# Interleaving the pieces of the last x chunk in a two-layer graph network kernel

## The diff under test

The three pieces go through TensorE and ScalarE interleaved: the second piece is transposed and copied while the first is in its third ReLU, the third piece while the second is between its second and third layer, and the second piece's fourth layer comes after the third piece's first layer. The third layer of the pieces is written to bank 4 (VectorE's scratch for chunks before) instead of bank 0, which the transposes use. VectorE makes the y1 rows of the first piece ahead of the last piece's sum, those of the second inside the carry, those of the third right after it, and the joint row's square root and scale come last, where before the y1 rows of all pieces stood between the joint row's sum of squares and its scaling. ScalarE's `deviate(LAST - 1)` comes after the second piece's copies.

```diff
+        h3_end = bank[4]
             def turn_x(c, v, s, t0, pairs):
                 need(pe, a_xT, c * 2 + v)
-                need(pe, a_h3, c * 2 + (v if c is LAST else 0))
+                need(pe, a_h3, c * 2)
-            def mlp_3(c, v, pairs=PAIRS):
+            def mlp_3(c, v, pairs=PAIRS, o=h3_ps):
+                if v == 0 and pairs is ENDS:
+                    need(pe, v_xc, LAST)
                 for g in range(2):
-                    ins = pe.matmul(h3_ps[:, 0:n], ...
+                    ins = pe.matmul(o[:, 0:n], ...
+            mlp_T_end(0)
             for j in range(NE):
-                mlp_T_end(j)
                 mlp_1(LAST, j, ENDS)
+                if j > 1:
+                    mlp_4_end(j - 1)
                 mlp_2(LAST, j, ENDS)
-                mlp_3(LAST, j, ENDS)
-                mlp_4_end(j)
+                if j == 1:
+                    mlp_T_end(2)
+                mlp_3(LAST, j, ENDS, h3_end)
+                if j == 0:
+                    mlp_T_end(1)
+                    mlp_4_end(0)
+            mlp_4_end(NE - 1)
             carry(1)
...
+            x_T(LAST, 0, ENDS)
+            deviate(LAST - 2)
+            square_x(LAST - 1)
+            keep_x_end(0)
             for j in range(NE):
-                x_T(LAST, j, ENDS)
-                if j == 0:
-                    deviate(LAST - 2)
-                    square_x(LAST - 1)
-                keep_x_end(j)
                 relu_1(LAST, j, ENDS)
                 relu_2(LAST, j, ENDS)
-                relu_3(LAST, j, ENDS)
+                if j == 1:
+                    x_T(LAST, 2, ENDS)
+                    keep_x_end(2)
+                relu_3(LAST, j, ENDS, h3_end)
                 if j == 0:
+                    x_T(LAST, 1, ENDS)
+                    keep_x_end(1)
                     deviate(LAST - 1)
+                else:
+                    deviate_end(j - 1)
             act.sem_inc(a_mk, 1)
-            for j in range(NE):
-                deviate_end(j)
+            deviate_end(NE - 1)
...
                 pick_old_end(j)
+                if j > 0:
+                    make_y1_end(j - 1)
             j = NE - 1
             sum_messages_end(j)
             send_tails(1)
...
             square_x1_end(j)
+            make_y1_end(j - 1)
             carry_back(1, at)
-            pick_old_end(j)
             at.link(dve.tensor_reduce(st[:, 1, 0:1], car[:, 1, :], AX, ALU.add))
+            make_y1_end(j)
             at.link(dve.scalar_tensor_tensor(out=carc[:, :], ...
+            pick_old_end(j)
             at.link(dve.scalar_tensor_tensor(out=j_new[:, :], ...
             at.link(dve.tensor_tensor(j_sq[:, :], j_new[:, :], j_new[:, :], ALU.mult))
             dve.tensor_reduce(j_rstd[:, :], j_sq[:, :], AX, ALU.add).then_inc(v_jss, 1)
-            for j in range(NE):
-                make_y1_end(j)
             dve.wait_ge(a_jsd, 1)
```

More of the change, by code:

```diff
@@ L672, in mlp_3 @@
                     need(pe, a_xT, c * 2 + 2)
+                if v == 0 and pairs is ENDS:
+                    need(pe, v_xc, LAST)
                 for g in range(2):
-                    ins = pe.matmul(h3_ps[:, 0:n], w3s[:, g, :], h2[:, g, 0:n], start=(g == 0), stop=(g == 1))
+                    ins = pe.matmul(o[:, 0:n], w3s[:, g, :], h2[:, g, 0:n], start=(g == 0), stop=(g == 1))
                 ins.then_inc(t_h3, 1)
@@ L856, in relu_2, with relu_3 @@
                     nc.scalar.activation(h2[:, g, 0:n], h2_ps[g][:, 0:n], ACT.Relu, bias=b2c[:, 0:1]).then_inc(a_h2, 1)
-            def relu_3(c, v, pairs=PAIRS):
+            def relu_3(c, v, pairs=PAIRS, o=h3_ps):
                 n = pairs[v] * P
@@ L861, in relu_3 @@
                 need(act, t_m, c * 2 + v)
-                nc.scalar.activation(h3[:, 0:n], h3_ps[:, 0:n], ACT.Relu, bias=b3c[:, 0:1]).then_inc(a_h3, 1)
+                nc.scalar.activation(h3[:, 0:n], o[:, 0:n], ACT.Relu, bias=b3c[:, 0:1]).then_inc(a_h3, 1)
             def spread_mask(c, stage):
```

## The program it belongs to

```python
def layer0(x, src, dst):                     # edge MLP, mean over the edges of a node
    x_j, x_i = x[src], x[dst]
    h = relu(concat([x_i, x_j - x_i]) @ W1 + b1)
    h = relu(h @ W2 + b2)
    h = relu(h @ W3 + b3)
    m = h @ W4 + b4
    s, cnt = segment_sum(m, dst), segment_sum(1, dst)
    return s / maximum(cnt, 1)

def layer1(x, src, dst, w):                  # Chebyshev, K = 3
    deg = segment_sum(w, dst)
    dinv = where(deg > 0, rsqrt(maximum(deg, 1e-12)), 0)
    w_hat = -dinv[dst] * w * dinv[src]
    prop = lambda v: segment_sum(w_hat[:, None] * v[src], dst)
    T1 = prop(x)
    T2 = 2 * prop(T1) - x
    return relu(x @ W[0] + T1 @ W[1] + T2 @ W[2] + b)

x = layernorm(x + layer0(x, src, dst))
x = layernorm(x + layer1(x, src, dst, edge_weight))
```

## The kernel as it stood

| what | before |
|---|---|
| time, median of 3 | 1296.89 us (1296.79 to 1296.92) |
| the profiled execution: its own time, its span | 1296.12 us, 1294.3 us |
| busy: PE, DVE, ACT, POOL | 42%, 57%, 24%, 73% of the span |
| chain that ended last, by engine | POOL 64%, issue 24%, PE 5%, DVE 3%, DMA 3%, ACT 1% |
| y gathers (L500, 392 of them) | 370.0 us busy, 944 ns each; 127.8 us idle before them, 126.3 of it issue |
| granted TensorE clock, 486.5 to 497 us / 497 to 505 / 505 to 511 | 0.61 / 0.57 / 0.50 |
| TensorE busy in the same stretches | 8.89 of 10.5 us / 5.89 of 8 / 4.22 of 6 |

### One profiled run, no edit

One profiled execution on the slowest core, in us unless ns is written; L12 is line 12 of the kernel. 1 busy time (PEld: TensorE's weight loads), 2 busy tenths in 40 slices (PEclk: granted clock), 3 DMA queues, 4 the chain that ended last, 5 costly groups with the idle time before them and its releaser, 6 DMA issues.

```text
span 1294.3 us, 11487 instructions
## 1 busy us (share of the span) xinstructions
PE 540.9 (42%) x2415; PEld 400.8 (31%) x2415; DVE 738.4 (57%) x1697; ACT 313.0 (24%) x593; POOL 940.4 (73%) x994
## 2 busy tenths in 40 slices
PE   1475565555565456232332202333230567455500
PEld 0243333333333333222232202222220467445500
DVE  6665444544554467777776766777665465443420
ACT  0143222222232232222222212222221222112100
POOL 6777777777777772677777766777777777777775
PEclk9897766777777875666656556566655555555555
DMA  1201011111111110222222212212211000000000
GB/s 30 52 14 21 14 20 20 20 20 20 20 20 20 20 21 19 85 71 69 88 87 88 88 49 78 68 52 71 73 44 44 13 12 11 11 11 11 11 12 8
DMA packets 44549, 48.88 MB, mean 38 GB/s; under 512 B 21097, under 2 KB 41200, under 8 KB 44528
## 3 DMA queue, kind: packets, MB, share of 16 engines
q0 software_dynamic: 31488, 15.74, 7.3%
q1 hardware_dynamic: 12880, 32.82, 7.1%
q10 hardware_dynamic: 160, 0.10, 0.0%
HBM read 26.52 MB, written 22.52 MB: 38 GB/s over the span
## 4 chain that ended last, share of the span: by engine, by line
POOL 64%; issue 24%; PE 5%; DVE 3%; DMA 3%; ACT 1%; POOLq 0%; DVEq 0%; ACTq 0%
POOL x_ring L500 26%; POOL y_ring L500 25%; POOL out_dram L581 12%; PE bank L796 2%; DMA y_ring<-y_by_slot,si_ring 2%; PE bank L674 1%; PE bank L786 1%; PE bank L665 1%; DVE sc_in L1318 1%; DMA y_by_slot<-j_y,j_i 0%; PE bank L658 0%; DVE sc_out L1231 0%; DMA y_by_slot<-T 0%; PE bank L691 0%; DVE bank L1294 0%
## 5 line engine op out<-in xcount | busy, mean ns | idle before, releaser
L500 POOL DMA_INDIRECT y_ring<-y_by_slot,si_ring x392 | 370.0, 944 | 127.8 <-issue 126.3
L581 POOL DMA_INDIRECT out_dram<-o_ring,di_ring x196 | 192.6, 983 | 61.4 <-issue 60.5
L500 POOL DMA_INDIRECT x_ring<-in_x_dram,di_ring x196 | 185.8, 948 | 60.6 <-issue 60.3
L500 POOL DMA_INDIRECT x_ring<-in_x_dram,si_ring x196 | 186.4, 951 | 59.7 <-issue 59.4
L1218 DVE SCALAR_TENSOR_TENSOR hits<-bank,src,place 128x196 f32<-128x196 f32 x196 | 74.9, 419 | 207.9 <-PE bank L628 204.5
L750 PE MATMUL bank<-ident,x1d 128*128 128x128 f32 x196 | 43.7, 378 | 256.2 <-DVE x1d L1305 256.2
L750 PEld LDWEIGHTS bank<-ident,x1d 128*128 128x128 f32 x196 | 34.8, 200 | 259.6 <-issue 243.8
L796 PE MATMUL bank<-wf,ZT 128*128 128x32 f32 x392 | 87.9, 392 | 27.4 <-ACT ZT L1048 27.4
L796 PEld LDWEIGHTS bank<-wf,ZT 128*128 128x128 f32 x392 | 88.1, 332 | 32.9 <-ACT ZT L1048 32.9
L766 PEld LDWEIGHTS bank<-wd,x1T 128*128 128x128 f32 x392 | 81.3, 286 | 4.1
L766 PE MATMUL bank<-wd,x1T 128*128 128x128 f32 x392 | 80.0, 370 | 0.0
(11 more groups left out here) (269 smaller groups left out, 1267.2 us busy)
## 6 DMA issues: line engine op xcount, KB each, us to landing
xin<-in_x_dram SPq DMA_DIRECT2D x13, 960.0 KB
out_dram<-od SPq DMA_DIRECT2D x13, 960.0 KB
y_ring<-y_by_slot,si_ring POOLq DMA_INDIRECT x392, 2.3
y_by_slot<-T SPq DMA_DIRECT2D x27, 224.0 KB, 2.0
x_ring<-in_x_dram,di_ring POOLq DMA_INDIRECT x196, 2.4
x_ring<-in_x_dram,si_ring POOLq DMA_INDIRECT x196, 2.4
out_dram<-o_ring,di_ring POOLq DMA_INDIRECT x196, 2.1
brow<-in_L_gnn_b_dram SPq DMA_DIRECT2D x1, 192.0 KB
```

The costliest lines, as they stand in the source:

```text
L500: nc.gpsimd.indirect_dma_start(out=ring, out_offset=None, in_=table, in_offset=bass.IndirectOffsetOnAxis(ap=idx[:, s, k:k + 1], axis=0)).t ...
L581: nc.gpsimd.indirect_dma_start(out=out[:, :], out_offset=bass.IndirectOffsetOnAxis(ap=di_ring[:, s, k:k + 1], axis=0), in_=o_ring[:, s, k, ...
```

## On the chip

The edit hardly moved the run time (-0.3%).

The changed kernel took 1291.84 us (median of 22 runs, 1289.68 to 1293.02) against 1296.84 us for the kernel before (22 runs, 1290.82 to 1297.87). The ratio is 0.997, with a 95% interval of 0.996 to 0.9979, so 2.7 to 5.2 us of 1296.84 are gone (it is not the ratio of the two medians, which would be 0.9961). The profiled execution took 1292.89 us, its span 1291.1 us instead of 1294.3.

The account below looks back on a forecast made before the run. The last chunk's stretch was taken as one chain through TensorE, ScalarE and VectorE, with VectorE becoming the limit. The joint write moving from 520.87 to about 517.6 gave 3.2 us; 3.0 was taken off, predicting 1293.9 us, range 1292.4 to 1296.0.

Parts of the forecast that it names:

- VectorE then becomes the limit: Last chunk's pieces: once messages come earlier, VectorE limits; it had idled from 508.96 to 511.05 before the last piece.
- Where the change acts, GpSimd issues nothing: its last x gather is done: Last chunk's stretch: GpSimd idle, x gathers finished, y gathers waiting for all y1 stores and the joint row.
- The last messages at 508.6: Third piece's end on TensorE: interleaving saves 0.7 and another 1.65 us, so messages come at 508.6 instead of 510.96.
- VectorE free at 509.5: VectorE after the second piece: free at 509.5, so the last piece starts 1.5 us earlier.
- The joint row sets the joint write, 8.1 us after the last piece is taken: Last chunk's tail: joint row ready at 516.9 sets the write at about 517.6, instead of the last store at 520.87.
- The y gathers pass it on whole: Behind the stretch: GpSimd issues y gathers back to back, so the stretch's saving, 3.2 us, should reach the kernel's end whole.
- The fear that the clock would fall: Strongest way to slower: TensorE's clock low throughout, 2.2 us of costs against 1.5 saved, 1297.6 us; slower given 0.05.

## Afterwards

### Why the prediction was right, and where it was off

**The main cause.** Before the change VectorE stood idle for 4.4 us of the last chunk, waiting for the second and third piece's messages. After it these waits are gone, and the stretch from the first transpose of the last chunk to the joint rows' write fell from 38.98 to 34.79 us. VectorE takes the last piece 2.8 us sooner (the 4.4, less 1.1 for the first piece's y1 rows that it now makes there and 0.5 for a later start), and from there to the write it needs 1.4 us less. With only TensorE's and ScalarE's part of the change the stretch was 33.47 us, 1.8 us of which one layer of the first piece gave, at the upper clock in that trace, and the kernel took 1293.50 us against 1297.37; with only VectorE's part 37.28 us and 1295.05. The two gains do not add up, since the first piece's y1 rows are free only while VectorE idles.

**The gain hangs on the clock.** Two things brought the messages early: the interleaved order, and TensorE's granted clock, which was 0.51 from 498 to 504 us before and 1.00 after. With matmuls without a reader at TensorE's waits, which held the clock at 1.00 through all three pieces, the old order took 32.20 us for the stretch and the new one 31.71 (0.5 us less, or 1.5 counted from where VectorE had finished its work before), and the two kernels took the same time (1289.98 and 1290.02 us). So the order by itself shortens little once the clock is up. How much of the 4.2 us was the clock can be estimated from the old order's rows at 1.00: the second piece took 4.06 us instead of 6.40 from its second layer to the end of its fourth, and the third piece 3.81 instead of 5.32 from its first layer to the end of its fourth, so the last messages would come 3.9 us earlier. VectorE would then take the last piece some 25.3 us into the stretch, and with the old tail of 9.8 us the stretch would be about 35.1 us, close to the 34.79 of the new order. By this estimate nearly all of the difference between the two traces is the clock. The times fit: 5 of the old kernel's 22 lie between 1290.82 and 1291.76 us, the changed kernel's level, the others between 1294.23 and 1297.87.

Whether the interleaved order is what kept the clock up is not shown. It was up in the second piece in all three traces of that order without filler matmuls, and fell early in that piece in all three of the old order. The Trainium skill tells in "TensorE: Matmul & The Clock Gate", section "A second HAM failure mode: psum-queue depth-cycling", of a kernel in which TensorE idles briefly and often between groups of matmuls, so that its clock goes back and forth between the two levels. The kernel before agrees, with 1.00 near 497 and 0.51 from 498 to 504 and pauses of about 0.5 us between the layers, but after the change TensorE paused for 0.34 to 1.02 us and the clock held, so pauses alone do not tell the two orders apart. What the order gives while the clock is low, which is the case that was forecast, no trace shows. The nearest is the one with TensorE's and ScalarE's part alone: there the clock fell at 501, the third piece's third layer took 1.22 us as before, and VectorE still did not wait for it.

**"VectorE then becomes the limit": right.** After the change the chain of waits lies on VectorE from 497.07 to 515.57 us but for the carry's hops. Computing the third piece's third layer three times over, 0.9 us more of TensorE, left the stretch at 34.82 us.

**"Where the change acts, GpSimd issues nothing: its last x gather is done": wrong.** In the kernel before that gather started only at 495.95, 14 us into the stretch:

```profile
495.95 0.94 POOL L500 DMA_INDIRECT x_ring<-in_x_dram,si_ring  x1 [0.30 <-issue]
```

So the third piece's transpose could be moved forward only as far as its gather allowed. With TensorE's and ScalarE's part alone it waited 1.62 us for it, at next to no cost for VectorE; after the whole change it did not wait.

**"The last messages at 508.6", 2.4 us earlier by overlap alone: off.** They were there at 506.78, although the stretch began 0.81 us later. The term kept the layers' durations of the kernel before, nearly all at the lower clock, and the second and third piece ran at the upper one: the second piece's second layer took 1.13 us instead of 2.08, the third piece's third layer 0.71 instead of 1.22. Most of this did not count, as VectorE took the last messages 2.3 us after they were there.

**"VectorE free at 509.5", 27.6 us into the stretch: mis-sized.** It was 26.39 us. VectorE worked from 498.76 to 509.09 without waiting for messages; the second piece's were there at 502.64, and it came to them at 504.24. Of the 1.2 us, some 0.9 are a wait for the second piece that the forecast left room for, at the lower clock, and that did not come; the rest is the later start on the first piece, reckoned at 0.8 us and measured at 0.46. Together that is more than the difference between the 3.2 us forecast for the stretch and the 4.2 measured. Had the clock been at the lower level in these pieces after the change too, part of it would be lost; no such trace was taken.

**"The joint row sets the joint write, 8.1 us after the last piece is taken": right, 0.3 us short.** It was 8.40 us (509.09 to 517.49), against 9.82 before, and the trace names the joint row, no longer a y1 store, as what released GpSimd. The square root that is no longer hidden cost 0.36 us of VectorE's time, as forecast.

**"The y gathers pass it on whole": nearly.** The first y gather started 4.2 us earlier and the end came 3.2 us earlier. In between, GpSimd's longest pause in the first round of gathers was 3.32 us instead of 2.50, while the joint write itself had been 0.82 us shorter, so these two cancel. The 4.2 us of the stretch less the 0.81 us by which it started later are 3.4, and 3.2 of them reached the end.

**The fear that the clock would fall** with the new order was the wrong way round: it fell in the old order and held in the new one. That the forecast came near is therefore in part luck: its 3.0 us were worked out for a clock that stays as it was, and the larger gain came with one that rose. The median of 22 runs moved by 5.0 us, more than the 3.0 forecast, and 1291.84 us lies 0.6 us below the range that was given (1292.4 to 1296.0); the ratio of 0.997 on the 1296.89 us known then is 1293.0, inside it, and its interval (2.7 to 5.2 us) holds both the forecast and the stretch. The old order's times spread over 7 us (1290.82 to 1297.87), the new one's over 3.3 (1289.68 to 1293.02), which fits a stretch that follows TensorE's clock before and VectorE after. No trace of one of the short executions of the old kernel was taken, so that its spread comes from the clock is argued, not shown. The mean clock of whole executions points that way: of 55 others of the old kernel, the four under 1293 us had 0.643 to 0.645, the remaining 51 on average 0.640 (0.634 to 0.644).

### What to carry to other kernels

When a chain passes from engine to engine piece by piece, look for the engine whose waits are named after the others, and interleave the pieces so that it never runs dry. Moving work that is ready into its idle time is worth as much as that idle time and no more. Before an order is credited with a gain, hold TensorE's granted clock equal in both orders: here the gain of 4.2 us in the stretch shrank to 0.5 to 1.5, and in the times to none. And an operation that waits for a transfer holds what stands behind it on its engine, here for 1.62 us in one run, so look up when the gather lands before a transpose is put early; it cost little here only because VectorE was not ready for the result.

### What was not expected of the hardware

Filler matmuls that nobody reads shortened the old kernel by 5.85 us (1295.83 to 1289.98, medians; the interval of the ratio gives 2.9 to 6.5 us): the clock stayed at 1.00 through the pieces, and the second layer of the first piece took 1.98 us instead of 3.78, at no change to the algorithm. In the old order the clock rose only near the end of the first piece and fell 2 to 4 us later in all three traces that were taken of it (twice the kernel before, once with VectorE's new order); in the interleaved order it held to about 501, 506 and 509 us in the three traces.
